# Stores moved to the Sync queue, normalisation first in VectorE's slot, and spectra in DRAM laid out by image, row and channel

**Trace summary.** How to read it: one execution, slowest core, us unless ns; L and a number is a source line. 1 busy time by engine, 2 the same in 40 slices (tenths; PEclk the granted TensorE clock), 3 DMA queues, 4 the chain that set the end, 5 groups by cost and what they waited for, 6 DMA issues and landing times. The chain is left out here.

```text
span 12685.6 us, 206433 instructions
## 1 busy us (share of the span) xinstructions
PE 11852.7 (93%) x63008; PEld 7445.4 (59%) x63008; DVE 9470.4 (75%) x22777; ACT 8494.0 (67%) x17701; POOL 4572.3 (36%) x3372
## 2 busy tenths in 40 slices
PE   9979997998899799999699679999999999999999
PEld 5556666666666544444588545555555555555555
DVE  7767776777677555555788468888888888888887
ACT  6646664665566366666699557777777777777776
POOL 8957884785788344444000011111111111111110
PEclk9989998999899799999899889999999999999999
DMA  3264546546454611110000320000000000000000
GB/s 107 108 136 153 163 156 149 167 163 158 148 169 154 124 54 48 48 48 31 8 1 0 117 50 7 14 8 14 7 14 8 14 8 14 7 14 8 8 7 13
DMA packets 869059, 831.55 MB, mean 66 GB/s; under 512 B 619216, under 2 KB 813520, under 8 KB 830544
## 3 DMA queue, kind: packets, MB, share of 16 engines
q1 hardware_dynamic: 471696, 472.62, 12.7%
q10 hardware_dynamic: 396288, 346.06, 9.1%
HBM read 449.17 MB, written 369.43 MB: 65 GB/s over the span
## 5 line engine op out<-in xcount | busy, mean ns | idle before, releaser
L2263 PE MATMUL ff_kvp<-ff_w,ff_table 128*128 128x512 f32 x8192 | 4220.9, 597 | 0.3 <-ACT ff_kvt L2150 0.2
L2184 ACT ACTIVATE ff_e<-ff_sump,ff_minus 128x512 f32<-128x512 f32 x4096 | 2813.1, 687 | 1269.0 <-PE ff_sump L2255 1255.9
L2100 DVE SCALAR_TENSOR_TENSOR ff_w<-ff_sump,ff_e 128x512 f32<-128x512 f32 x4096 | 2789.8, 684 | 654.2 <-ACT ff_e L2184 611.7
L2255 PE MATMUL ff_sump<-ff_zt,ff_pick 128*128 128x512 f32 x4096 | 3212.1, 784 | 2.4 <-DVE ff_w L2100 1.3
L663 POOL TENSOR_TENSOR p_rstd<-p_ssq,p_power 128x16 f32<-128x16 f32 x768 | 2410.1, 3157 | 571.3 <-DVE p_ssq L685 571.3
L2263 PEld LDWEIGHTS ff_kvp<-ff_w,ff_table 128*128 128x128 f32 x8192 | 1435.6, 190 | 715.7 <-issue 595.0
L2255 PEld LDWEIGHTS ff_sump<-ff_zt,ff_pick 128*128 128x128 f32 x4096 | 776.2, 190 | 1065.6 <-issue 746.6
L992 POOL TENSOR_TENSOR p_rstd<-p_ssq,p_power 128x16 f32<-128x16 f32 x256 | 744.0, 2906 | 931.4 <-DVE p_ssq L1051 931.4
L835 PEld LDWEIGHTS p_acc<-p_wconv,p_hin 128*128 128x128 f32 x6144 | 764.8, 196 | 439.6 <-issue 439.4
L2018 POOL TENSOR_TENSOR ff_nthr<-ff_minus,ff_thr 128x1 f32<-128x1 f32 x512 | 97.0, 189 | 2424.1 <-DVE ff_thr L2091 2424.1
L835 PE MATMUL p_acc<-p_wconv,p_hin 128*128 128x128 f32 x6144 | 892.4, 289 | 0.0
(11 more groups left out here) (267 smaller groups left out, 23094.8 us busy)
## 6 DMA issues: line engine op xcount, KB each, us to landing
h_odd<-p_hout ACTq DMA_DIRECT2D x64, 2048.0 KB, 6.3
p_hin<-h_odd SPq DMA_DIRECT2D x64, 2048.0 KB, 12.2
h_even<-p_hout ACTq DMA_DIRECT2D x64, 2048.0 KB
p_hin<-h_even SPq DMA_DIRECT2D x64, 2048.0 KB, 11.2
spectrum_in<-p_xq ACTq DMA_DIRECT2D x256, 144.0 KB, 2.5
m_xi<-spectrum_in SPq DMA_DIRECT2D x48, 768.0 KB, 9.9
spectrum_out<-m_yo ACTq DMA_DIRECT2D x48, 768.0 KB, 9.4
p_yq<-spectrum_out SPq DMA_DIRECT2D x128, 288.0 KB, 12.9
```

Of the source, the lines that this page charges most:

```text
L2100: dve.scalar_tensor_tensor(out=w[:, c % 4, :], in0=sump[c % 3][:, :], scalar=0.0, in1=e[:, c % 4, :], op0=ALU.is_ge, op1=ALU.mult).then_in ...
L2184: act.activation(e[:, c % 4, :], sump[c % 3][:, :], ACT.Exp, bias=minus8[:, 0:1]).then_inc(exped, 1)
L2255: pe.matmul(sump[c % 3][:, :], pick[:, place % 2, c % 8, :], zt[:, b.parity, place, :], start=True, stop=True).then_inc(summed, 1)
L2263: pe.matmul(kvp[:, :], table[:, b.u, c, :], w[:, c % 4, :], start=(c == 0), stop=(c == KCH - 1)).then_inc(kv_made, 1)
```

**Starting point.**

| | before |
|---|---|
| median of three runs | 12,689.28 us |
| profiled execution: its time, and the span of its trace | 12,687.44 us, 12,685.6 us |
| busy: TensorE, VectorE, ScalarE, GpSimd | 93%, 75%, 67%, 36% |
| first pass | 0.8 to 831.5 us |
| mixing passes | 831.5 to 937.7, 1957.6 to 2060.1, 3080.2 to 3190.4, 4210.0 to 4320.3 us |
| middle passes | 937.7 to 1957.6, 2060.1 to 3080.2, 3190.4 to 4210.0 us |
| final pass | 4320.3 to 6031.3 us |
| attention and product keys | the rest |

**Reference program.**

```python
def spectral_conv(x, w1, w2):
    b, c, h, w = x.shape
    x_ft = jnp.fft.rfft2(x)
    out_ft = jnp.zeros((b, w1.shape[1], h, w // 2 + 1), dtype=x_ft.dtype)
    out_ft = out_ft.at[:, :, :M1, :M2].set(jnp.einsum('bixy,ioxy->boxy', x_ft[:, :, :M1, :M2], w1))
    out_ft = out_ft.at[:, :, -M1:, :M2].set(jnp.einsum('bixy,ioxy->boxy', x_ft[:, :, -M1:, :M2], w2))
    return jnp.fft.irfft2(out_ft, s=(h, w))
h = layer_norm(x @ fc0_w + fc0_b, ln0_g, ln0_b)
h = jnp.transpose(h, (0, 3, 1, 2))
for i in range(LAYERS):                      # LAYERS, M1, M2 = 4, 12, 12; 32 channels
    x1 = spectral_conv(h, w1r[i] + 1j * w1i[i], w2r[i] + 1j * w2i[i])
    x2 = jnp.einsum('bchw,oc->bohw', h, conv_w[i]) + conv_b[i][None, :, None, None]
    h = layer_norm(jnp.transpose(x1 + x2, (0, 2, 3, 1)), ln_g[i], ln_b[i])
    if i < LAYERS - 1:
        h = gelu(h)
    h = jnp.transpose(h, (0, 3, 1, 2))
h = jnp.transpose(h, (0, 2, 3, 1))
h = gelu(gelu(h @ fc1_w + fc1_b) @ fc2_w + fc2_b) @ fc3_w + fc3_b
...
h = h + attention(_layernorm(h[..., 0]))
h = h + product_keys(_layernorm(h))
```

**Modification.** All stores of the first, middle and final pass are issued by Sync instead of ScalarE, each some quads behind the loads. In the middle passes VectorE's slot begins with the normalisation and the sum of squares comes before the copies. The two spectra in DRAM were ordered frequency, row, image, channel and are now ordered frequency, image, row, channel: for the mixing, each image on its partition reads or writes one run of 48 x 32 floats (6 KB) in place of 48 runs of 128 bytes, and the passes store and load each image by itself, in runs of one row of 32 channels (128 bytes) in place of four images' 512 bytes. The mixing code itself is the same. The final pass has the same edits of loads as the middle one.

```diff
--- before.py
+++ after.py
@@ -274,10 +274,10 @@
             if s == 0 and which == 0:
                 take(8, 0, a2[:, 8:12, :].rearrange("p k n -> p (k n)"), fp[0][:, :])
             if s == 0 and which == 1:
-                stored(eng, x_stored, q, 2, 2)
+                stored(eng, x_stored, q, 2, 2 * QI)
                 take(9, 0, xq[:, q.parity, 0, :], fp[1][:, 0:384])
             if s == 1 and which == 0:
-                stored(eng, x_stored, q, 2, 2)
+                stored(eng, x_stored, q, 2, 2 * QI)
                 take(10, 0, xq[:, q.parity, 1, :], fp[0][:, 0:384])
@@ -291,11 +291,30 @@
+                def store_x(q):
+                    if q.exists:
+                        sp.wait_ge(f_act, q.n * FA + FA)
+                        sp.wait_ge(f_dve, q.n * FD + FD)
+                        for e in range(2):
+                            for i in range(QI):
+                                sp.dma_start(T["X"][q.n][i][:, 6 * e:6 * e + 6, :],
+                                             xq[64 * e:64 * e + ROWS, q.parity, :, :].rearrange("p s (k n) -> p (s k) n", k=3)[:, :, C * i:C * i + C]).then_inc(x_stored[q.parity], 16)
+
+                def store_h(q):
+                    if q.exists:
+                        sp.wait_ge(ln_made, q.n * GROUPS + GROUPS)
+                        sp.dma_start(hdst[q.n], hout[:, q.parity, :]).then_inc(h_stored[q.parity], 16)
+
                 def body(q):
                     load_in(q + 1)
                     load_weights(sp, T, 0, q)
-
-                quad_times(sp, body, last=QUADS)
+                    store_x(q + -4)
+                    store_h(q + -3)
+
+                quad_times(sp, body, last=QUADS + 4)
+                for p in range(2):
+                    sp.wait_ge(h_stored[p], 16 * QUADS // 2)
+                    sp.wait_ge(x_stored[p], 32 * QI * QUADS // 2)
 
             @blk.gpsimd
             def _(pool):
@@ -398,37 +417,17 @@
-                def store_x(q):
-                    if q.exists:
-                        act.wait_ge(f_act, q.n * FA + FA)
-                        act.wait_ge(f_dve, q.n * FD + FD)
-                        for e in range(2):
-                            act.dma_start(T["X"][q.n][:, 6 * e:6 * e + 6, :],
-                                          xq[64 * e:64 * e + ROWS, q.parity, :, :].rearrange("p s (k n) -> p (s k) n", k=3)).then_inc(x_stored[q.parity], 16)
-
-                def store_h(q):
-                    if q.exists:
-                        wait(act, ln_made, q.n * GROUPS + GROUPS)
-                        act.dma_start(hdst[q.n], hout[:, q.parity, :]).then_inc(h_stored[q.parity], 16)
-
                 def body(q):
                     for s in range(GROUPS):
                         squares(q, s)
                         z_copy(q + 1, s)
                         evacuate(act, copy, f_act, 0, q, s)
-                        if s == 1:
-                            store_x(q + -2)
                         affine(*q.back(s, 3))
-                        if s == 3:
-                            store_h(q + -1)
 
                 act.wait_ge(prepared, NPREP)
                 act.wait_ge(consts_in, ALL_IN)
                 act.wait_ge(filled, FILLS)
                 quad_times(act, body)
-                for p in range(2):
-                    act.wait_ge(h_stored[p], 16 * QUADS // 2)
-                    act.wait_ge(x_stored[p], 32 * QUADS // 2)
 
             @blk.tensor
             def _(pe):
@@ -639,14 +638,34 @@
                 def load_y(q):
                     if q.exists:
                         wait(sp, z_made, (q.n - 2) * ZU + 3)
-                        sp.dma_start(yq[:, q.parity, :, :], T["Y"][q.n]).then_inc(y_loaded[q.parity], 16)
+                        for i in range(QI):
+                            sp.dma_start(yq[:, q.parity, :, C * i:C * i + C], T["Y"][q.n][i]).then_inc(y_loaded[q.parity], 16)
+
+                def store_x(q):
+                    if q.exists:
+                        sp.wait_ge(f_act, q.n * FA + FA)
+                        sp.wait_ge(f_dve, q.n * FD + FD)
+                        for e in range(2):
+                            for i in range(QI):
+                                sp.dma_start(T["X"][q.n][i][:, 6 * e:6 * e + 6, :],
+                                             xq[64 * e:64 * e + ROWS, q.parity, :, :].rearrange("p s (k n) -> p (s k) n", k=3)[:, :, C * i:C * i + C]).then_inc(x_stored[q.parity], 16)
+
+                def store_h(q):
+                    if q.exists:
+                        sp.wait_ge(hout_copied, q.n * GROUPS + GROUPS)
+                        sp.dma_start(hdst[q.n], hout[:, q.parity, :]).then_inc(h_stored[q.parity], 16)
 
                 def body(q):
                     load_in(q)
                     load_y(q + 1)
                     load_weights(sp, T, layer + 1, q)
-
-                quad_times(sp, body, last=QUADS)
+                    store_x(q + -3)
+                    store_h(q + -2)
+
+                quad_times(sp, body, last=QUADS + 3)
+                for p in range(2):
+                    sp.wait_ge(h_stored[p], 16 * QUADS // 2)
+                    sp.wait_ge(x_stored[p], 32 * QI * QUADS // 2)
 
             @blk.gpsimd
             def _(pool):
@@ -711,11 +730,11 @@
 
                 def body(q):
                     for s in range(GROUPS):
+                        normalise(*q.back(s, 2))
                         shift_up(*q.back(s, 4))
                         scale(*q.back(s, 3))
-                        normalise(*q.back(s, 2))
+                        sums(q, s)
                         f_copies(q, s)
-                        sums(q, s)
 
                 quad_times(dve, body, first=0)
 
...
@@ -808,7 +807,7 @@
                     wait(pe, z_copied, q.n * ZU + k)
                     if k < 3:
                         if k == 0:
-                            loaded(pe, y_loaded, q)
+                            loaded(pe, y_loaded, q, QI)
                         for d in range(4):
                             mm = pe.matmul(zbank[:, 128 * d:128 * d + 128], yq[:, q.parity, 4 * k + d, :], gi[:, :], start=True, stop=True)
                     else:
@@ -969,13 +968,27 @@
                 def load_y(q):
                     if q.exists:
                         wait(sp, z_made, (q.n - 2) * ZU + 3)
-                        sp.dma_start(yq[:, q.parity, :, :], T["Y"][q.n]).then_inc(y_loaded[q.parity], 16)
+                        for i in range(QI):
+                            sp.dma_start(yq[:, q.parity, :, C * i:C * i + C], T["Y"][q.n][i]).then_inc(y_loaded[q.parity], 16)
+
+                def store_out(q):
+                    if q.exists:
+                        wait(sp, out_biased, (q.n + 1) * (GROUPS // 2))
+                        dst = T["tok"][q.n].rearrange("i (g t r n) -> r i g t n", g=4, t=4, r=2)
+                        for r in range(2):
+                            for pair in range(2):
+                                at = 32 * (2 * r + pair)
+                                sp.dma_start(dst[r][2 * pair:2 * pair + 2],
+                                              o1[at:at + 2, q.parity, :, :].rearrange("p g (t n) -> p g t n", t=4)).then_inc(out_stored[q.parity], 16)
 
                 def body(q):
                     load_in(q)
                     load_y(q + 1)
-
-                quad_times(sp, body, last=QUADS)
+                    store_out(q + -2)
+
+                quad_times(sp, body, last=QUADS + 2)
+                for p in range(2):
+                    sp.wait_ge(out_stored[p], 64 * QUADS // 2)
 
             @blk.gpsimd
             def _(pool):
...
@@ -1221,9 +1220,9 @@
                 quad_times(pe, body)
 
 
-def loaded(eng, sems, q):
-
-    eng.wait_ge(sems[q.parity], q.uses(0) * 16)
+def loaded(eng, sems, q, each=1):
+
+    eng.wait_ge(sems[q.parity], q.uses(0) * 16 * each)
 
 
 def stored(eng, sems, q, before, each=1):
@@ -2325,9 +2324,9 @@
     T = dict(args)
     dram = lambda name, shape: nc.dram_tensor(name, shape, F32, kind="Internal").ap()
     T["h"] = [dram("h_even", [QUADS, 128, PX]), dram("h_odd", [QUADS, 128, PX])]
-    for name, t in (("X", dram("spectrum_in", [M2, ROWS, IMAGES, C])), ("Y", dram("spectrum_out", [M2, ROWS, IMAGES, C]))):
-        T[name] = t.rearrange("k r (q i) c -> q r k (i c)", i=QI)
-        T[name + "k"] = t.rearrange("k r n c -> k n r c")
+    for name, t in (("X", dram("spectrum_in", [M2, IMAGES, ROWS, C])), ("Y", dram("spectrum_out", [M2, IMAGES, ROWS, C]))):
+        T[name] = t.rearrange("k (q i) r c -> q i r k c", i=QI)
+        T[name + "k"] = t
     T["x"] = T["x"].rearrange("(q i) (j r) w c -> q (i j) (r w c)", i=QI, r=2)
     T["tok_rows"] = dram("tok", [IMAGES, H, W])
     T["tok"] = T["tok_rows"].rearrange("(q i) h w -> q i (h w)", i=QI)
```

More of the change, by code:

```diff
@@ L761, in z_copy @@
                              zbank[:, :].rearrange("p (b n) -> p b n", b=4)).then_inc(z_copied, 1)
[L763 to L774, removed]
                 def body(q):
@@ L781, in body @@
```

(8 more changed lines are left out.)

**After the run.** Faster: a run takes 2.9% less time than it did.

The changed kernel takes 12,325.78 us (median of four runs, 12,321.0 to 12,338.44) against 12,693.37 us for the kernel before beside it: a ratio of 0.9713 with a 95% interval of 0.9696 to 0.973. The forecast was 12,470 us within 12,370 to 12,590. The profiled execution took 12,327.04 us, and its span is 12,325.2 us.

A forecast was written before the change was run, and what follows sets the result against it. TensorE was taken to pace the middle passes and transfers to bound the mixing passes. Sum: 12,689 - 120 - 15 - 5 - 90 + 10 = 12,469 us; predicted 12,470 us, 12,370 to 12,590 in 8 cases of 10.

The forecast's parts named there:

- Middle passes: Three middle passes: TensorE idle 6.4%, about 195 us; normalisation first and stores off ScalarE were to bring 120 us back.
- Stores off ScalarE: Middle passes: ScalarE loses 102.2 us issuing stores before output copies, some passing to TensorE; part of the 120 us gain.
- First pass: First pass, about 830 us: of TensorE's 5.7% idle time, 15 us was to come back.
- Mixing passes: Four transfer-bound mixing passes: 6 KB runs on both sides end most of TensorE's 91.6 us spectrum wait, gaining 90 us.
- The price of the small pieces: Passes' 128-byte stores and loads: under 7.5 us transfer per 4,608 pieces; middle DMA share 0.48 to about 0.65, should fit.
- The strongest other side: Stores and loads wait in one queue: hidden states 3 us late in 96 middle quads, about 12,790 us; slower given 0.06.
- The 10 us for longer drains: Ends of four passes: longer drains were to cost about 10 us.
- The final pass: Final pass, TensorE 97% busy: a gain of about 5 us.

**Why the prediction had the right sign and too small a gain.**

**The main cause of the measured outcome is that VectorE normalises first in its slot of the middle passes.** TensorE needs that normalisation before it fills the accumulator again, and in the kernel before it stood behind the shift and the scale of other groups (0.68 and 0.70 us). With that one line moved and all else as before, the kernel took 12,458.3 us against 12,698.69 beside it, 240 us or 1.8% less, where the whole change brought 367.6 us; TensorE's wait for the normalisation fell from 137.9 to 8.7 us, a middle quad from 29.84 to 28.22 us, and TensorE was then busy in the whole of a quad. Moving the stores alone left the normal quad at 29.84 us and that wait at 145.7 us. The second cause is the layout of the spectra, 97.5 us in the mixing passes with order and stores kept, and the third the stores' move, about 30 us in the first pass.

**Middle passes: right place, gain mis-sized; this is the step that failed.** From an idle share of TensorE of 6.4%, or 195 us in three passes, the prediction took 120 us as the gain, without a reason for leaving the rest. The passes gave 220.3 us, and these 100 us are most of the 148 by which the forecast gain was short. Two things were missed. First, nearly all the idle time inside the quads went: over the whole passes, starts and ends included, it fell by 171.8 us (253.7 to 81.9), and inside them TensorE was busy for 650.00 of 650 us. Second, the idle share does not hold all that can be had: TensorE's busy time for the same instructions fell too, by 48.6 us (2,805.8 to 2,757.2). Every quad lost 1.62 us. The eight quads of a pass that load mixing weights had lasted longer, 33.1 us in the first middle pass in place of 29.84; ScalarE was held there for 3.3 to 4.7 us by two issues, and TensorE, once idle, ran on at a granted clock of 0.94 over these quads, so that the loss also showed as busy time (30.0 us a quad where normal ones had 28.36). A table of windows over these quads would have shown it. That the clock falls with idleness agrees with the Trainium skill, "TensorE: Matmul & The Clock Gate", Part 1: "the default state is throttled, and activity releases the throttle."

**Stores off ScalarE: true, but not added to the order.** The prediction said that ScalarE's time for stores passes on to TensorE. With the stores moved alone the middle passes lost 75.7 us and the kernel took 12,565.33 us against 12,686.3. But only the quads that load weights gained there, and the order alone, with the stores still on ScalarE, had already brought these to 28.22 us as well: its two issues of the spectrum store take 0.82 us there. With both, the old layout kept, the kernel took 12,416.36 us, 270 us less, where the two alone gave 210 and 121. On top of the order the stores' move is worth 33 us in the first pass (837.6 to 804.6). In the middle passes it adds nothing in the quads; their sum fell from 2,855.3 to 2,834.8 us, but all of this lies in starts and ends, and with the normalisation moved alone and the stores on ScalarE it was 2,830.5.

**First pass: too small.** The prediction gave 15 us of its 5.7% idle time, again without a reason; it lost 27.3, and 29.7 with the stores moved alone. Two issues take ScalarE 0.82 us in nearly every quad there, and the quads went from 24.9 to 24.03 us. The issuing time is not the whole of it: with the same store issued by ScalarE one slot later the quads took 24.4 us, so about half of the gain can be had by another place in the quad. The Trainium skill, "DMA: Bandwidth & Descriptors", section Issuing engines are not separate DMA queues, says that issuing from another engine saves only the time that the sequencer takes, and that this is usually small beside the transfer. The traces agree in size: 0.9 us of a quad of 24.9 beside two issues of 0.82 us, 3% of this pass.

**Mixing passes: the size nearly right, less than half of it by the step that was named.** The prediction said that runs of 6 KB end most of TensorE's wait of 91.6 us for the read tile, and put 90 us; 101.9 came. But the wait fell only to 48.9 us, one wait of about 12 us at the start of each pass. The other 59.3 us are busy time (299.2 to 239.9 us for the same instructions): the granted clock rose from 0.62 to 0.73 in the four passes to 0.76 to 0.84, and a transpose went from a median of 417 ns to 273. So the number came out by luck, as this second term was not in it. The prediction named both sides of the spectrum but had counted only the wait for the read one; either side in long runs brings 49 us. The page "DMA: Bandwidth & Descriptors" of the Trainium skill puts the shortest transfer for full rate at 512 bytes (Specifications); the traces show the direction for 128 bytes against 6 KB, 9.9 against 6.1 us to landing, and not that threshold.

**The price of the small pieces: right.** They should fit beside the rest, and no quad of the first or the middle passes is longer with them: 24.04 and 28.22 us, against 24.03 and 28.22 with order and stores changed and the old layout. The DMA share rose to 0.59 where 0.65 was expected. The strongest other side, loads late by 3 us a quad behind stores in one queue, did not come up: the hidden state lands in 10.0 us at the median, of a quad of 28.22. A loss does come with the layout when ScalarE issues its eight stores: 3.9 to 7.8 us of ScalarE in each middle quad, and 13,086.05 us in all. The 10 us for longer drains did not come: the time from the last load of a hidden state to the end of a middle pass was 84.7 to 87.2 us before and 81.3 to 83.3 after. The final pass gave 2.8 us for 5, which is too small to be told from nothing.

**What to carry to other kernels.**

In an engine's fixed order of a slot, the operation that frees what the bottleneck engine waits for goes first; one moved line was worth 1.8% here, and the view that shows it is the idle time just before the bottleneck's instructions, with what ended it. An idle share is no ceiling where the clock falls with idleness, as the slowed instructions count as busy, so look at stretches that differ, such as those with an extra load, by themselves. Put a layout with many small transfers on the side that has DMA time to spare and issue it from an engine that does nothing else: the same layout was 97.5 us of mixing gained when Sync issued the stores and a loss of 400 us in all when ScalarE did.

**What the runs showed of the hardware that was not expected.**

- Two issues of one store take ScalarE 0.82 us in most normal middle quads and 3.3 to 4.7 us in those that also load weights. With the same weight loads they take 0.82 us when they come 1 us earlier after the store of the hidden state, and 0.82 to 1.5 us when they come 4.4 us later. Why is not settled. Eight issues of a quarter of the size take 3.9 us in most normal quads and up to 7.8 in those with a weight load.
- GpSimd's power of 128 x 16 elements became shorter in the middle passes, from a mean of 3,158 ns (stores moved alone) to 2,900 ns (order alone), with no edit of it. In the old order VectorE followed the sums, which release it, with the shift, an operation on two tensors in SBUF; in the new ones with a copy or the normalisation, which read PSUM. The Trainium skill, "SBUF — State Buffer", section Who interferes with whom, says that a VectorE instruction with two SBUF inputs contends with a GpSimd instruction that reads SBUF. The traces agree only in part, by 0.26 us and where GpSimd starts beside such an instruction: with the normalisation first, shift and scale run in the middle of the power and it still takes 2.90 us (last lines below). VectorE hardly waited for it in the kernel before (2.5 us in all), so it isn't the cause of the gain.

```profile
L679 POOL TENSOR_TENSOR p_rstd<-p_ssq,p_power 128x16 f32<-128x16 f32 x768 | 2410.1, 3158 | 502.7 <-DVE p_ssq L701 502.7
```

```profile
L663 POOL TENSOR_TENSOR p_rstd<-p_ssq,p_power 128x16 f32<-128x16 f32 x768 | 2222.6, 2900 | 538.7 <-DVE p_ssq L685 525.1
```

The first of these is from the page of the kernel with the stores moved alone, the second from that with the order alone. From the timeline of the kernel with the normalisation moved alone, the normalisation, the power, the shift and the scale:

```profile
1474.96 0.68 DVE L693 TENSOR_TENSOR p_normed<-p_acc,p_rstd 128x512 f32<-128x512 f32 x1
...
1475.12 2.90 POOL L663 TENSOR_TENSOR p_rstd<-p_ssq,p_power 128x16 f32<-128x16 f32 x1 [2.75 <-DVE p_ssq L685]
...
1475.56 0.68 DVE L707 TENSOR_TENSOR p_normed<-p_normed,p_pack 128x512 f32<-128x512 f32 x1
...
1476.15 0.68 DVE L701 TENSOR_TENSOR p_normed<-p_normed,p_pack 128x512 f32<-128x512 f32 x1
```

- Attention and product keys, whose code is the same, took 6,646 to 6,649 us in the profiled executions of kernels with the stores on Sync and 6,653 to 6,656 in those with them on ScalarE. These 8 us are left open.
